# Small-head attention with two heads side by side in 32 array rows each, in chunks of two heads and four key tiles

## The diff under test

In the small-head stages a score matmul reads only the 32 rows of its head, so it takes 32 rows and 128 query columns instead of 128 rows and 512 columns; a chunk holds two heads and up to four key tiles, each head in one bank of the slot, and the heads alternate. The maxima are made for two heads at a time in two banks, each from its own 32 rows; the short rest stays as it was. The negated maxima go to row 0 of each head's own rows, with four small copies. The product with the values waits for the two chunks of four tiles; there are six probability buffers for four. The context and the weights of keys and values are loaded once and doubled on the chip; the loads, casts, query bias and projections of the later groups have another order and partly another engine, and `ctx_hi`, which a later stage reads, is filled in the folded stage by ScalarE. In the folded stage there are six probability buffers, and the products with the values come in two batches a step.

```diff
-    SB, MB, PB = 2, 3, 4
-    CHUNKS = [list(range(2 * c, min(2 * c + 2, KT))) for c in range(-(-KT // 2))]
-    NCH = len(CHUNKS)
+    SB, MB, PB = 2, 3, 6
+    QUADS = [list(range(4 * c, min(4 * c + 4, KT))) for c in range(-(-KT // 4))]
+    NQ, NCH = len(QUADS), 2 * len(QUADS)
...
-        timed.append((head + 3.7, dict(kind="QA")))
+        timed.append((head + 2.5, dict(kind="WS")))
+        timed.append((head + 5.4, dict(kind="QA")))
         for n in range(1, G):
             for h in range(2):
-                timed += [(head + 1.2 + 1.4 * (2 * (n - 1) + h), dict(kind="K", g=n, half=h)), (head + 1.3 + 1.4 * (2 * (n - 1) + h), dict(kind="KD", g=n, half=h))]
-            timed.append((head + 1.4 + 1.4 * (2 * (n - 1) + 1), dict(kind="QD", g=n)))
+                timed += [(head + 3.2 + 1.3 * (2 * (n - 1) + h), dict(kind="K", g=n, half=h)), (head + 3.3 + 1.3 * (2 * (n - 1) + h), dict(kind="KD", g=n, half=h))]
+            timed.append((head + 3.4 + 1.3 * (2 * (n - 1) + 1), dict(kind="QD", g=n)))
         for k in range(len(SIXES)):
-            timed.append((head + 9.6 + 1.4 * k, dict(kind="V", six=k)))
+            timed.append((head + 10.6 + 1.25 * k, dict(kind="V", six=k)))
...
-            pieces = [(j, k) for k in range(TAIL) for j in range(HG)] + [(0, TAIL)]
+            pieces = [(j, k) for k in range(TAIL) for j in range(0, HG, 2)] + [(0, TAIL)]
             for i, (j, k) in enumerate(pieces):
-                timed.append((window + i * KT / len(pieces), dict(kind="M", j=j, piece=k, first=i == 0, **f)))
+                timed.append((window + i * KT / len(pieces), dict(kind="M" if k < TAIL else "MT", j=j, piece=k, first=i == 0, **f)))
             for k in range(NCH):
-                timed += [(base + 2 * k - 2, dict(kind="S", chunk=k, queries=q2, **f)),
-                          (base + (2 * (k | 1) + 2.6 if k < NCH - 3 else last + 1.5 * (k == NCH - 1 and u == G * QT - 1)), dict(kind="PV", chunk=k, **f))]
+                timed.append((base + min(2 * k, 12 + 0.25 * k - 1.5) - 2, dict(kind="S", chunk=k, queries=q2, **f)))
+
+            for k, after in enumerate((4.6, 8.6, 13.1, 14.6 if u == G * QT - 1 else 13.1)):
+                timed.append((base + after, dict(kind="PV", quad=k, **f)))
...
-        lent = [op for op in plan.steps if op["kind"] in ("M", "Q1", "Q2", "T", "W", "O")]
-        for i, op in enumerate(lent):
-            op["bank"], op["before"] = ps_m[i % MB], lent[i - MB] if i >= MB else None
+        lent = [(op, k) for op in plan.steps if op["kind"] in ("M", "MT", "Q1", "Q2", "T", "W", "O") for k in range(2 if op["kind"] == "M" else 1)]
+        for i, (op, k) in enumerate(lent):
+            op.setdefault("banks", []).append(ps_m[i % MB])
+            op.setdefault("before", []).append(lent[i - MB] if i >= MB else None)
+            op["bank"] = op["banks"][0]
...
-            before = op["before"]
-            if before and before["kind"] == "M":
-                engine.wait_ge(mr, at(before, "mr"))
-            elif before:
-                engine.wait_ge(mf, at(before, "mf"))
+            for before in op["before"]:
+                if before and before[0]["kind"] == "M":
+                    engine.wait_ge(mr, at(before[0], "mr", 1 - before[1]))
+                elif before and before[0]["kind"] == "MT":
+                    engine.wait_ge(mr, at(before[0], "mr"))
+                elif before:
+                    engine.wait_ge(mf, at(before[0], "mf"))
...
+                w.load_part(sp, "wk_b", "wk_b0", slice(0, 1))
                 sp.dma_start(g.ident[:, :], first["ident"]).then_inc(id_in, 16)
-                for n in ("wk_a", "wk_b", "wq"):
-                    w.load_part(sp, n, n + "0", slice(0, 1))
+                w.load_part(sp, "wq", "wq0", slice(0, 1))
                 w.load_each(sp, "bq")
-                for n in ("wk_a", "wk_b", "wq"):
-                    w.load_part(sp, n, n + "1", slice(1, G))
-                w.load_each(sp, "wv_a", "wv_b", "wo", "bo")
+                w.load_part(sp, "wk_b", "wk_b1", slice(1, G))
+                w.load_each(sp, "wv_b")
+                w.load_part(sp, "wq", "wq1", slice(1, G))
+                w.load_each(sp, "wo", "bo")
                 sp.dma_start(g.ctx_v[:, :, :], first["ctxV"]).then_inc(v_in, 16)
...
-                    for i, t in enumerate(CHUNKS[op["chunk"]]):
+                    for i, t in enumerate(QUADS[op["chunk"] // 2]):
                         n = rows(t)
-                        r = nc.tensor.matmul(slot[0:n, i * N:(i + 1) * N], k16[:, op["g"], t * P:t * P + n],
-                                             q16[:, op["g"], :, op["q"] * P:(op["q"] + 1) * P], start=True, stop=True)
+                        for k in range(2):
+                            j = op["chunk"] % 2 * 2 + k
+                            own = slice(W * j, W * j + W)
+                            r = nc.tensor.matmul(slot[0:n, k * N + i * P:k * N + (i + 1) * P], k16[own, op["g"], t * P:t * P + n],
+                                                 q16[own, op["g"], j, op["q"] * P:(op["q"] + 1) * P], start=True, stop=True)
                     r.then_inc(qk, 1)
-                    m = op["count"]["pv"] - PB - 1
+                    m = op["count"]["pv"] - PB - 2
...
                     pe.wait_ge(ex, at(op, "pv", PB))
-                    for i, t in enumerate(CHUNKS[op["chunk"]]):
+                    for i, t in enumerate(QUADS[op["quad"]]):
                         n = rows(t)
                         for j in range(HG):
                             h0 = (op["g"] * HG + j) * HV
+                            c0 = j % 2 * N + i * P
                             r = nc.tensor.matmul(ps_o[W * j:W * j + HV, 0:P], v[0:n, t, h0:h0 + HV],
-                                                 prob[0:n, m % PB, i * N + j * P:i * N + (j + 1) * P], start=t == 0, stop=t == KT - 1)
-                    r.then_inc(pv, 1)
-                elif k == "M":
+                                                 prob[0:n, (m + j // 2) % PB, c0:c0 + P], start=t == 0, stop=t == KT - 1)
+                    r.then_inc(pv, 2)
+                elif k in ("M", "MT"):
...
                     bank_free(pe, op)
                     bank, (k0, n) = op["bank"], WIDTHS[op["piece"]]
-                    for i in range(HG if op["piece"] == TAIL else 1):
-                        r = nc.tensor.matmul(bank[:, i * n:(i + 1) * n], q16[:, op["g"], op["j"] + i, op["q"] * P:(op["q"] + 1) * P],
-                                             k16[:, op["g"], k0:k0 + n], start=True, stop=True)
+                    if op["u"] == 0 and op["piece"] == 0:
+                        keep_busy(1, bank)
+                    if k == "MT":
+                        for j in range(HG):
+                            r = nc.tensor.matmul(bank[:, j * n:(j + 1) * n], q16[:, op["g"], j, op["q"] * P:(op["q"] + 1) * P],
+                                                 k16[:, op["g"], k0:k0 + n], start=True, stop=True)
+                    else:
+                        for j, bank in zip((op["j"], op["j"] + 1), op["banks"]):
+                            own = slice(W * j, W * j + W)
+                            r = nc.tensor.matmul(bank[:, 0:n], q16[own, op["g"], j, op["q"] * P:(op["q"] + 1) * P],
+                                                 k16[own, op["g"], k0:k0 + n], start=True, stop=True)
                     r.then_inc(mm, 1)
...
                         for j in range(HG):
-                            r = nc.tensor.matmul(op["bank"][MROW:MROW + 1, j * P:(j + 1) * P], negm[:, op["par"], j:j + 1], g.ident16[:, :], start=True, stop=True)
+                            r0 = W * j + MROW
+                            r = nc.tensor.matmul(op["bank"][r0:r0 + 1, 0:P], negm[:, op["par"], j:j + 1], g.ident16[:, :], start=True, stop=True)
...
                 for h, (c0, n) in enumerate(HALVES):
-                    for part in range(2):
-                        act.dma_start(stage[part * DC:(part + 1) * DC, c0:c0 + n], first["ctxT"][:, c0:c0 + n]).then_inc(ctx_in[h], 16)
+                    act.dma_start(stage[:, c0:c0 + n], first["ctxT"][:, c0:c0 + n]).then_inc(ctx_in[h], 16)
...
-                    nc.scalar.activation(prob[0:n, m % PB, 0:width], op["slot"][0:n, 0:width], ACT.Exp).then_inc(ex, 1)
+                    if tiles == 4:
+                        nc.scalar.activation(prob[:, m % PB, :], op["slot"][:, :], ACT.Exp).then_inc(ex, 1)
+                    else:
+                        nc.scalar.activation(two_banks(prob[:, m % PB, :], n, tiles), two_banks(op["slot"][:, :], n, tiles), ACT.Exp).then_inc(ex, 1)
...
-                    nc.scalar.activation(q16[MROW:MROW + 1, op["g"], :, op["q"] * P:(op["q"] + 1) * P],
-                                         op["bank"][MROW:MROW + 1, 0:N].rearrange("p (j q) -> p j q", j=HG), ACT.Copy).then_inc(mf, 1)
+                    for j in range(HG):
+                        r0 = W * j + MROW
```

(140 more changed lines are left out.)

3 lines of the change are left out of this document (1 added, 2 removed).

## The program it belongs to

```
x = x + L0_xattn(layernorm(x), ctx_512, ctx_512, ...)   # small heads: 16 heads of 8
x = x + L0_ffn(layernorm(x), ...)
x = x + L1_xattn(layernorm(x), ctx_512, ...)            # 16 heads of 64 (folded)
x = x + L1_ffn(layernorm(x), ...)
x = x + L2_xattn(layernorm(x), ctx_512, ctx_512, ...)
x = x + L2_ffn(layernorm(x), ...)
x = x + L3_xattn(layernorm(x), ctx_512, ...)            # small heads: 16 heads of 8
x = x + L3_ffn(layernorm(x), ...)

def _L0_xattn_ref(q, k, v, Wq, bq, Wk, bk, Wv, bv, Wo, bo):
    qh = (q @ Wq + bq).reshape(B, LQ, HEADS, D_K).transpose(0, 2, 1, 3)
    kh = (k @ Wk + bk).reshape(B, LKV, HEADS, D_K).transpose(0, 2, 1, 3)
    vh = (v @ Wv + bv).reshape(B, LKV, HEADS, D_K).transpose(0, 2, 1, 3)
    scores = jnp.einsum('bhqd,bhkd->bhqk', qh, kh) * scale
    attn = jax.nn.softmax(scores, axis=-1)
    out = jnp.einsum('bhqk,bhkd->bhqd', attn, vh)
    concat = out.transpose(0, 2, 1, 3).reshape(B, LQ, D_MODEL)
    return concat @ Wo + bo
```

## Where the time went without the edit

| | |
|---|---|
| time, median of 3 runs | 591.6 us (591.52 to 593.27) |
| profiled execution, its own time | 591.87 us |
| its span (slowest core; all cores 585.8 to 590.1) | 590.1 us |
| busy in the span: PE / PEld | 468.5 us (79%) / 257.5 us (44%) |
| busy in the span: DVE / ACT / POOL | 337.2 / 306.2 / 312.9 us (57 / 52 / 53%) |
| granted TensorE clock, mean by core | 0.844 to 0.855 of full speed |

### One profiled run, no edit

One profiled execution on the slowest core, in us unless ns is written; L12 is line 12 of the kernel. 1 busy time (PEld: TensorE's weight loads), 2 busy tenths in 40 slices (PEclk: granted clock), 3 DMA queues, 4 the chain that ended last, 5 costly groups with the idle time before them and its releaser, 6 DMA issues. The chain is left out here.

```text
span 590.1 us, 10424 instructions; the slowest of 8 cores (585.8 to 590.1 us)
## 1 busy us (share of the span) xinstructions
PE 468.5 (79%) x3902; PEld 257.5 (44%) x3902; DVE 337.2 (57%) x724; ACT 306.2 (52%) x491; POOL 312.9 (53%) x235
## 2 busy tenths in 40 slices
PE   6799899548448999999999733476787899999586
PEld 4445455417213454455544422223454554545263
DVE  3688786238556655655553037233454888882364
ACT  4678788404351454444444403322563778987443
POOL 2999974026100587787778900030154999981034
PEclk9899999955577999999999955556696899999688
DMA  7300330040000000000000000001102001320000
GB/s 179 86 3 2 77 88 10 24 90 0 0 25 13 0 2 2 1 0 1 1 2 0 1 12 1 1 1 30 31 2 59 1 2 41 95 61 23 1 1 9
DMA packets 10988, 14.42 MB, mean 24 GB/s; under 512 B 3494, under 2 KB 6193, under 8 KB 10811
## 3 DMA queue, kind: packets, MB, share of 16 engines
q1 hardware_dynamic: 10619, 12.94, 8.8%
q10 hardware_dynamic: 320, 0.82, 0.7%
HBM read 13.62 MB, written 0.13 MB: 23 GB/s over the span
## 5 line engine op out<-in xcount | busy, mean ns | idle before, releaser
L742 DVE TENSOR_REDUCE a_mx<-a_ps_m 128x1 f32<-128x512 f32 x192 | 122.3, 684 | 31.9 <-PE a_ps_m L504 31.1
L628 ACT ACTIVATE a_prob<-a_ps_s 128x1024 f32<-128x1024 f32 (+1 forms) x112 | 105.1, 959 | 21.6 <-PE a_ps_s L463 18.2
L1365 DVE TENSOR_REDUCE a_mx<-a_ps_m 128x1 f32<-128x400 f32 (+1 forms) x128 | 69.8, 571 | 41.4 <-PE a_ps_m L1249 40.1
L1312 ACT ACTIVATE a_prob<-a_ps_s 128x1024 f32<-128x1024 f32 (+1 forms) x56 | 53.6, 962 | 71.4 <-PE a_ps_s L1226 70.7
L1415 POOL TENSOR_TENSOR a_sum_w<-a_sum_w,a_prob 128x1024 f32<-128x1024 f32 x32 | 75.2, 2350 | 12.2 <-ACT a_prob L1312 9.0
L504 PE MATMUL a_ps_m<-a_k,a_q 128*128 128x512 f16 (+1 forms) x256 | 70.1, 340 | 0.7 <-POOL a_q L809 0.3
L463 PE MATMUL a_ps_s<-a_q,a_k 128*128 128x512 f16 (+1 forms) x208 | 63.2, 381 | 3.1 <-ACT a_prob L628 1.4
L483 PE MATMUL a_ps_o<-a_prob,a_v 128*9 128x128 f32 (+1 forms) x1664 | 54.5, 273 | 0.0
L1411 POOL TENSOR_TENSOR a_sum_w<-a_prob 128x1024 f32<-128x1024 f32 x8 | 18.9, 2357 | 62.7 <-ACT a_prob L1312 62.7
L1238 PE MATMUL a_ps_o<-a_prob,ctx_v 128*64 128x256 f32 (+1 forms) x416 | 52.0, 387 | 0.0
L483 PEld LDWEIGHTS a_ps_o<-a_prob,a_v 128*9 128x9 f32 (+1 forms) x1664 | 40.7, 90 | 16.9 <-issue 16.5
(11 more groups left out here) (372 smaller groups left out, 820.2 us busy)
## 6 DMA issues: line engine op xcount, KB each, us to landing
a_raw_w<-in_f_wg SPq DMA_DIRECT2D x7, 256.0 KB, 7.7
a_raw_w<-in_f_wu SPq DMA_DIRECT2D x7, 256.0 KB, 3.4
a_raw_w<-in_f_wd SPq DMA_DIRECT2D x7, 256.0 KB, 3.3
weights<-in_f_we SPq DMA_DIRECT2D x1, 512.0 KB
weights<-in_a_wq SPq DMA_DIRECT2D x1, 512.0 KB, 5.3
weights<-in_a_wo SPq DMA_DIRECT2D x1, 512.0 KB, 8.5
weights<-in_f_w SPq DMA_DIRECT2D x2, 256.0 KB, 2.8
ctx_v<-in_ctxV SPq DMA_DIRECT2D x1, 416.0 KB, 5.7
```

Of the source, the lines that this page charges most:

```text
L628: nc.scalar.activation(prob[0:n, m % PB, 0:width], op["slot"][0:n, 0:width], ACT.Exp).then_inc(ex, 1)
L742: nc.vector.reduce_max(mx[:, op["par"], op["j"], op["piece"]:op["piece"] + 1], bank[:, 0:n], AX.X).then_inc(mr, 1)
L1312: nc.scalar.activation(prob[0:n, m % PB, 0:width], ps_s[m % SB][0:n, 0:width], ACT.Exp).then_inc(ex, 1)
L1365: nc.vector.reduce_max(mx[:, op["q"], op["j"], op["piece"]:op["piece"] + 1], ps_m[(op["count"]["mm"] - 1) % MB][:, 0:n], AX.X).then_inc(mr, 1)
```

## Measured

Run time went up by 8.4%.

The changed kernel takes 642.5 us (median of 4 runs, 640.5 to 659.3) against 591.6 us: 1.084 times as long (95% interval 1.080 to 1.089), 51 us slower. The forecast was 577 us. In some executions of any of these kernels one die of four cores runs at a lower clock than the other and the time is some per cent longer; medians and ranges hold all runs, ratios only the runs free of this, and a kernel given without a ratio had at most one run free of it.

A forecast was written before the change was run, and what follows sets the result against it. TensorE was taken as the limit before, VectorE as ending last in small-head units after. Savings of 11 us (units), 3 (folded stage) and 1 (start) gave 591.6 - 15 = 577 us, range 567 to 588.

The forecast's parts named there:

- TensorE is the limit at the full granted clock, and the matmuls will overlap: Small-head units: TensorE busy 10.00 of 10 us at full clock; heads in different array rows would stream together.
- The price list in full-clock durations: Matmul costs used for small-head units: 0.21 us per further 512-column matmul, 0.12 for four short ones, 0.033 per value record.
- two heads in different rows stream side by side: Small-head units: maxima matmuls (2.5 us) and score matmuls (2.7 us) could both halve, taking TensorE from 10.0 to about 7.4 us.
- A unit of 9.4 us: Small-head unit after the change, against about 10.2 us before: 0.8 us x 14 units, 11 us saved.
- 8.8 us of VectorE a unit: Small-head units: 12 reductions of 0.684 us and two short ones, so VectorE ends last after the change.
- the three PSUM banks of the maxima, taken in pairs, and the longer copy of the negated maxima leave gaps: Small-head units: paired banks and a four-piece copy leave gaps, putting a unit at 9.4 us over VectorE's 8.8.
- 3 us for fewer switches to the value products: Folded stage: value products in two batches instead of four per step, 16 fewer switches at a guessed 0.2 us.
- Start, 1 us: Ahead of the first keys: one load instead of two of context and weights may give 1 us.
- The rival named as the strongest: Small-head units: no overlap, 52 score matmuls for 13, layout changes 0.5 us a unit, giving 599 us; slower given 0.11.

## Review

### Why the prediction was wrong

The main cause: in the small-head stages TensorE was granted half its clock for most of the time once their matmuls read 32 rows instead of 128. A small-head stage has eight units, each four heads for 128 queries, and 14 unit lengths of a core can be counted between the negated maxima of its two stages. Over the 112 of eight cores the clock was 0.625 in the mean and a unit took 12.29 us; the same instructions took 9.63 us in the eight units that had the full clock, and 13.66 in the 35 at about half. With every matmul back at 128 rows and nothing else changed, the clock was 1.00 in every unit. That kernel still took 618.8 us, since it also gives up what the packed rows had gained. For a core's 14 units, 14 x (12.29 - 9.63) = 37 us. The last unit of each stage and the feed-forward stage behind it took 89.5 and 62.3 us instead of 83.1 and 55.0 (means of eight cores), at a clock of 0.55 and 0.71 instead of 0.63 and 0.85. With all rows back they took 83.6 and 56.3 us at 0.63 and 0.85: so about 12 of these 14 us go with the rows and the clock, and 2 with the new order.

- "TensorE is the limit at the full granted clock, and the matmuls will overlap": the first half was taken from the kernel before and carried over without being asked again. This is the step that failed: the sum had no term for the clock, and the change altered what the engine does. The price list in full-clock durations (0.21 us for 512 columns, 0.033 us a record for the value products) no longer held: an untouched group of 32 value records went from 1.06 to 1.89 us.
- That two heads in different rows stream side by side, which takes 2.6 us a unit off TensorE: right. It was busy for 9.26 us a unit before and for 6.55 in the units at full clock after. A pair of 512-column matmuls took 0.39 us instead of 0.59 to 0.61, and eight 128-column matmuls with their loads 0.40 instead of 0.61 with 128 rows. The Trainium skill, "TensorE: Matmul & The Clock Gate", Part 3 (Packing small matmuls), says that matmuls in distinct row groups run at the same time; the traces agree for two groups. It also says that a weight load overlaps with matmuls in flight only where the row group differs. The traces do not bear out that "only": in the kernel before, in a stretch (43 to 53 us) whose loads were all of 128 rows, loads were busy for 5.46 us and matmuls for all 10.00.
- A unit of 9.4 us: close to the 9.63 us measured at full clock, but the unit before was put at 10.2 us, where the mean of 112 units is 9.43. It was worked out from one 10 us window and VectorE's share of it, with 8.8 us of VectorE a unit. That term was too large: each reduction lasts 0.684 us, but two in a row take 1.29 together, and VectorE was busy for 8.05 us a unit. So the 0.8 us a unit, 11 us in all, were not there even at full clock: at full clock the change costs 0.2 us a unit. Even with the clock kept, the forecast gain was not there.
- That the three PSUM banks of the maxima, taken in pairs, and the longer copy of the negated maxima leave gaps, priced with 0.6 us a unit (9.4 over VectorE's 8.8): right in kind, mis-sized. The new order of the work with 128-row matmuls takes 11.56 us a unit at full clock, 2.1 more than before. Taking one bank at a time brings that to 10.36 us, and the kernel from 618.8 to 596.7 us: 22 us for taking the banks in pairs. The packed rows hide most of it while the clock lasts (9.63 us). The other 0.9 us of the new order (score chunks of two heads and four key tiles, four copies of the negated maxima for one) were not taken apart.
- So the steps of a unit are 9.43 before, 11.56 with the new order, 9.63 with the rows packed at full clock, and 12.29 with the clock that was granted.
- Folded stage (16 heads of 64), 3 us for fewer switches to the value products: the size is right, but it stood on a guessed 0.2 us a switch with no row behind it, and that is luck. From its first reduction to its last negated maxima the stage went from 136.0 to 132.9 us, with blocks of 32 and 20 records of value products where they had 16. No kernel undid this part alone, so that the switches are the reason isn't shown.
- Start, 1 us: 1.8 us measured (first negated maxima at 30.1 instead of 31.8 us).
- The rival named as the strongest, that heads in different rows would not overlap and that changes of layout would cost 0.5 us a unit (a figure that no row stood behind), gave the right side for a wrong reason. 599 us was still 43 us short, and the range of 567 to 588 had no room for a clock that changes.

What stays open is how much of the lower clock is owed to the rows and how much to TensorE standing idle. Rows matter at the same share of idle time: with TensorE busy for 0.77 of a unit at full clock, the clock was 0.723 in the mean where the maxima were 32-row matmuls one at a time, and 0.945 where they were pairs of 32-row matmuls with a 128-row matmul added ahead of each. But no kernel here kept all matmuls at 32 rows and TensorE without gaps.

### What to carry to other kernels

Before pricing a change of matmul shape in durations of the kernel before, ask whether the granted clock will still be the one in that profile: here matmuls of 32 rows ran two at a time, and for most of the stage at half the clock. Look for repeated units with the same instructions and set their lengths beside their clock (9.4 us at 1.00, 13.4 at 0.50): that prices the clock in one trace. And a buffer count is a look-ahead: of three banks used in twos only one is left for the next pair, so TensorE can't run a whole pair ahead, which cost 1.2 us a unit at full clock.

### What the runs showed of the hardware

- With maxima matmuls of 32 rows, one at a time, the granted clock in the units was 0.723, with the same matmuls at 128 rows 0.981. The first left TensorE idle for longer (busy 7.33 of 9.49 us a unit at full clock, against 9.05 of 10.13). But 26 of its units stood at 0.53 or less although TensorE was then busy for 11.54 of 12.81 us.
- Filling with 128-row matmuls that nothing reads, six a unit, brought the clock of the units from 0.625 to 0.945, and the kernel from 642.5 to 629.6 us (one run). At full clock TensorE was busy for 8.63 of 11.20 us a unit there, the same 0.77 as with 32-row maxima one at a time and no filling, where the clock was 0.723.
- With twelve such matmuls a unit TensorE was busy for 0.91 of a unit at full clock and the clock was 0.914; with all matmuls of 128 rows and none added it was busy for 0.84 and the clock 1.00.
- Eight loads and matmuls of 32 rows and 128 columns, alternating between two row groups, took 0.40 us; of 128 rows 0.61 us, and at half clock 0.61 us for those of 32 rows.
